# An adjacency also passed transposed: the K stage and the fill read it straight from SBUF

## The edit

The host passes `adjT`, the adjacency with its last two axes swapped, beside `adj`. Both TensorE transposes of W are gone. The slots become `turned` (6 slots of 128 x 1024, from `adjT`) and `plain` (2 slots, from `adj`), and the K stage is worked in place in `turned`: GpSimd adds `plain` to `turned`, VectorE multiplies that by the sigmoid, which ScalarE leaves in its PSUM bank, and sums the row degree in the same instruction; the degree factor is multiplied in when ScalarE and VectorE split to `khi` and `klo`, now with 1024 columns at once. The stationary is made once per graph (`kstat`). The fill reads `turned` in pieces of 128 x 1024. The stores of the output go to ScalarE's queue, the K stage stands behind groups 14 to 124, and the fill of the next graph begins at group 144.

```diff
-K_SPAN = (27, 136)
-FILL_AT, FILL_EVERY = 151, 3
-FILL2_EVERY, FILL3_AT, FILL3_EVERY = 2, 8, 4
+T_RING, W_RING, SPLITS = 6, 2, 3
+K_SPAN = (14, 124)
+FILL_AT = 144
+SWAP_AT = 5
+SUM_LEAD = 4
...
             def load_k(kb, u):
-                    sp.wait_ge(strip_turned, kb * CH + 2 * (u - 1))
-                sp.dma_start(stage[:, u % 2, :].rearrange("p (t m) -> p t m", m=P),
-                             adj[kb, h * H:(h + 1) * H, i * P:(i + 1) * P].rearrange("(t p) m -> p t m", p=P))\
+                free_slot(kb, u, first)     # waits for klo_ready or alo_ready of the slot's last user
+                sp.dma_start(turned[:, u % T_RING, :], adjT[kb, i * P:(i + 1) * P, h * H:(h + 1) * H])\
...
-                    nc.gpsimd.tensor_tensor(kraw[:, q % SIMS, :], tsum[:, q % SUMS, :], kraw[:, q % SIMS, :],
-                                            ALU.mult).then_inc(k_ready, 1)
+                    if q % 2 == 0:
+                        pool.wait_ge(summed, kb * KH + u + 1)
+                        pool.wait_ge(turned_loaded[u % T_RING], 16 * (per_slot[u % T_RING] * kb + u // T_RING + 1))
+                    half = turned[:, u % T_RING, o:o + CHUNK]
+                    nc.gpsimd.tensor_tensor(half, half, plain[:, u % W_RING, o:o + CHUNK], ALU.add)\
+                        .then_inc(tsum_ready, 1)
...
# ScalarE
+                    elif name == "sim":
+                        act.wait_ge(logits_ready, kb * CH + q + 1)
+                        nc.scalar.activation(bank[:, :], bank[:, :], ACT.Sigmoid,
+                                             scale=1.0 / U_SCALE ** 2).then_inc(sim_ready, 1)
+                    elif name == "split":
+                        act.wait_ge(deg_ready, kb * T + i + 1)
+                        if u >= SPLITS:
+                            act.wait_ge(k_used, kb * KH + u - SPLITS + 1)
+                        nc.scalar.activation(khi[:, u % SPLITS, :], turned[:, u % T_RING, :], ACT.Copy,
+                                             scale=dscale[:, i:i + 1]).then_inc(khi_ready, 1)
...
# VectorE
-                        nc.vector.tensor_tensor(tsum[:, q % SUMS, :], work[n.use[("strip", q)] % 2][:, :],
-                                                stage[:, 2 + u % 2, o:o + CHUNK], ALU.add).then_inc(tsum_ready, 1)
+                    elif name == "mul":
+                        dve.wait_ge(tsum_ready, kb * CH + q + 1)
+                        dve.wait_ge(sim_ready, kb * CH + q + 1)
+                        nc.vector.scalar_tensor_tensor(half, work[n.use[("logits", q)] % 2][:, :], 1.0, half,
+                                                       ALU.mult, ALU.mult,
+                                                       accum_out=kdeg[:, q // J, q % J:q % J + 1]).then_inc(k_ready, 1)
...
+                        nc.vector.scalar_tensor_tensor(klo[:, u % SPLITS, :], turned[:, u % T_RING, :],
+                                                       dscale[:, i:i + 1], khi[:, u % SPLITS, :],
+                                                       ALU.mult, ALU.subtract).then_inc(klo_ready, 1)
...
-                        nc.vector.scalar_tensor_tensor(alo[:, i, sl], kacc[f % J][:, :], A_SCALE, ahi[:, i, sl],
-                                                       ALU.mult, ALU.subtract).then_inc(alo_ready, 1)
+                        nc.vector.scalar_tensor_tensor(
+                            alo[part], turned[:, (KH + f) % T_RING, :].rearrange("p (t m) -> p t m", t=2),
+                            A_SCALE, ahi[part], ALU.mult, ALU.subtract).then_inc(alo_ready, 1)
...
# TensorE
-                        for k in range(TJ):
-                            o = ((q % 2) * TJ + k) * P
-                            mm = nc.tensor.transpose(bank[:, k * P:(k + 1) * P], stage[:, u % 2, o:o + P], ident[:, :])
...
-                        for k in range(TJ):
-                            o = k * 2 * P + (f % 2) * P
-                            mm = nc.tensor.transpose(kacc[f % J][:, k * P:(k + 1) * P], stage[:, s % 4, o:o + P],
-                                                     ident[:, :])
```

More of the change, by code:

```diff
@@ L25 @@
 LO = 2.0 ** 11
[L26 to L34, removed]
+T_NORM, T_CONV = 0, 4
+D_SCALE = 2.0 ** 7
+T_RING, W_RING, SPLITS = 6, 2, 3
+K_STAT = 3
 NORM_STEPS = 28
@@ L58 @@
         [(15, 17, 18, 20, 25), (17, 20, 21, 23, 28), (25, 27, 28, 30, 35), (33, 35, 36, 38, 42)]),
-    MESSAGES: (("fold", "rows"), [(15, 17), (17, 19), (25, 27), (31, 31)]),
+    MESSAGES: (("fold", "rows", "store"), [(15, 17, 20), (17, 19, 22), (25, 27, 30), (31, 31, 32)]),
 }
-K_SPAN = (27, 136)
-K_FOLDS = (137, 139, 143, 147)
-K_ROWS = (139, 141, 145, 147)
-K_STATS = (159, 160, 166, 166)
-FILL_AT, FILL_EVERY = 151, 3
-FILL2_EVERY, FILL3_AT, FILL3_EVERY = 2, 8, 4
+K_SPAN = (14, 124)
+K_FOLDS = (127, 133, 136, 139)
+K_ROWS = (129, 135, 138, 141)
+K_STATS = (147, 148, 157, 158)
+FILL_AT = 144
+SWAP_AT = 5
+SUM_LEAD = 4
 def k_steps():
-    steps = []
+    steps = [[] for _ in range(64 + SUM_LEAD + 8)]
+    for u in range(32):
+        steps[2 * u].append(("sum", u))
     for q in range(64):
[L77 to L81, removed]
+        steps[q + SUM_LEAD].append(("sim", q))
+        steps[q + SUM_LEAD + 1].append(("mul", q))
+    for i in range(16):
+        at = 4 * i + 4 + SUM_LEAD
+        steps[at] += [("deg", i, 0), ("deg", i, 1)]
+        steps[at + 1] += [("deg", i, 2), ("deg", i, 3)]
+        if i == 0:
+            steps[at].append(("kstat",))
+        for h in range(2):
+            steps[at + 2 + h].append(("split", 2 * i + h))
+            steps[at + 4 + h - (i == 15)].insert(0, ("kprod", 2 * i + h))
+    return steps
 def head_schedule():
@@ L91, in head_schedule @@
         steps.append(("rows", K_PRODUCT, c))
-    steps += [("fill", c, i) for c in (0, 1) for i in range(16)]
+    steps += [("fill", c, k) for c in (0, 1) for k in range(8)]
     return steps + [("stat", K_PRODUCT, c) for c in range(4)]
@@ L103, in body_schedule @@
                 behind[GROUPS * p + g].append((name, p, c))
-    for n in range(32):
-        at = n // FILL2_EVERY if n < 16 else FILL3_AT + (n - 16) // FILL3_EVERY
-        behind[at].append(("fill", 2 + n // 16, n % 16))
+    for n in range(16):
+        behind[n].append(("fill", 2 + n // 8, n % 8))
+    behind[SWAP_AT].append(("swap",))
     if more:
@@ L115, in body_schedule @@
             behind[K_STATS[c]].append(("stat", K_PRODUCT, c))
-        for n in range(32):
-            behind[FILL_AT + n // FILL_EVERY].append(("fill", n // 16, n % 16))
-    steps = [("swap",)]
+        for n in range(16):
+            behind[FILL_AT + n].append(("fill", n // 8, n % 8))
+    steps = []
     for p in range(5):
@@ L124, in body_schedule, with banks_freed @@
         steps += late
-    return steps
+    return banks_freed(steps)
+def banks_freed(steps):
+    ordered, users, moved = [], [], set()
+    for s in steps:
+        if s in moved:
+            continue
+        if s[0] == "sim" or is_post(s):
+            last = users[-2] if len(users) >= 2 else None
+            if last is not None and last[0] == "sim" and ("mul", last[1]) not in ordered:
+                ordered.append(("mul", last[1]))
+                moved.add(("mul", last[1]))
+            users.append(s)
+        ordered.append(s)
+    return ordered
 def is_norm(s):
@@ L212, in graph_stack @@
         alo = sb("alo", [P, T, N], F16)
[L214 to L220, removed]
+        turned = sb("turned", [P, T_RING, H])
+        plain = sb("plain", [P, W_RING, H])
+        khi = sb("khi", [P, SPLITS, H], F16)
+        klo = sb("klo", [P, SPLITS, H], F16)
+        stat = sb("stat", [P, 4, T, 2 * C], F16)
         xn = sb("xn", [P, T, C])
@@ L266, in graph_stack @@
         x_loaded = sem("x_loaded")
-        staged = [sem(f"slot_loaded{i}") for i in range(4)]
+        turned_loaded = [sem(f"turned_slot_loaded{i}") for i in range(T_RING)]
+        plain_loaded = [sem(f"plain_slot_loaded{i}") for i in range(W_RING)]
         stored = sem("out_stored")
@@ L303, in graph_stack @@
         block = ctx.enter_context(nc.Block())
+        per_slot = [len(range(k, KH + PIECES, T_RING)) for k in range(T_RING)]
         @block.sync
@@ L329, in load_a, with free_slot @@
-            def load_a(fb, n):
[L331 to L339, removed]
+            def free_slot(kb, n, first=False):
+                if n >= T_RING:
+                    last = n - T_RING
+                elif first:
+                    return
+                else:
+                    last, kb = (KH + PIECES - 1 - n) // T_RING * T_RING + n, kb - 1
+                if last < KH:
+                    sp.wait_ge(klo_ready, kb * KH + last + 1)
+                else:
+                    sp.wait_ge(alo_ready, kb * PIECES + last - KH + 1)
@@ L341, in _ @@
+            def load_a(fb, n):
+                c, k = n // (T // 2), n % (T // 2)
+                free_slot(fb, KH + n)
+                sp.dma_start(turned[:, (KH + n) % T_RING, :].rearrange("p (t m) -> p t m", t=2),
```

(101 more changed lines are left out.)

162 lines of the change are left out of this document (37 added, 125 removed).

## The program it belongs to

```python
h = relu(ln(x))
Ws = 0.5 * (W + swapaxes(W, -1, -2))
K = Ws * sigmoid(U @ U.T)                      # U is (2048, 16)
d = rsqrt(maximum(K.sum(-1), 1e-12))
x = x + w_scale * ((K * d[:, :, None] * d[:, None, :]) @ h)
h = relu(ln(x)); A = W + eye
x = x + (A @ h) / A.sum(2, keepdims=True)
h = relu(ln(x))                                # three graph convolutions
for Wm, Ws, b in layers:                       # relu after the first two
    h = W @ (h @ Wm.T) + h @ Ws.T + b
x = x + h
h = relu(ln(x))
x = x + (W / clip(W.sum(2, keepdims=True), 1)) @ h
```

## Baseline

| | before |
|---|---|
| time, median of 3 runs | 2899.53 us (2897.84 to 2902.75) |
| span of the profiled execution | 2892.8 us |
| PE busy | 2467.6 us (85%) |
| DVE busy | 2126.6 us (74%) |
| ACT busy | 1469.4 us (51%) |
| POOL busy | 1074.3 us (37%) |
| DMA queue 1 | 411.32 MB, 45.5% of 16 engines |
| chain that ended last | PE 54%, DVE 21%, issue 11%, DMA 5%, POOL 4% |

### Profiler output for the unedited kernel

One profiled execution on the slowest core, in us unless ns is written; L12 is line 12 of the kernel. 1 busy time (PEld: TensorE's weight loads), 2 busy tenths in 40 slices (PEclk: granted clock), 3 DMA queues, 4 the chain that ended last, 5 costly groups with the idle time before them and its releaser, 6 DMA issues.

```text
span 2892.8 us, 51421 instructions
## 1 busy us (share of the span) xinstructions
PE 2467.6 (85%) x12328; PEld 1268.3 (44%) x12328; DVE 2126.6 (74%) x4628; ACT 1469.4 (51%) x3298; POOL 1074.3 (37%) x1215
## 2 busy tenths in 40 slices
PE   4776899888988889888897889988899888988999
PEld 2334444354444544345443454435444354444543
DVE  4886777777877778877778677786777777787723
ACT  3664466354663556534565346644466355653411
POOL 4444344253443334333343344424344253443000
PEclk6777999999999999999999999999999999999999
DMA  4556445274552745436444454436455273542500
GB/s 127 175 175 191 146 153 160 87 224 127 161 155 71 229 132 166 141 120 188 146 150 131 142 178 146 154 110 189 133 161 160 74 237 119 159 159 80 176 1 8
DMA packets 474818, 415.22 MB, mean 144 GB/s; under 512 B 48482, under 2 KB 441698, under 8 KB 474466
## 3 DMA queue, kind: packets, MB, share of 16 engines
q1 hardware_dynamic: 474466, 411.32, 45.5%
HBM read 407.08 MB, written 4.19 MB: 142 GB/s over the span
## 4 chain that ended last, share of the span: by engine, by line
PE 54%; DVE 21%; issue 11%; DMA 5%; POOL 4%; ACT 3%; DVEq 1%; SPq 0%; ACTq 0%; POOLq 0%
PE pacc L928 25%; PE kacc L862 9%; PE work L852 8%; DMA stage<-in_adj 5%; PE kacc L878 4%; PE work L845 3%; DVE tsum L714 3%; PE work L907 3%; POOL kraw L436 2%; PE pacc L933 2%; DVE klo L654 2%; PE work L888 1%; DVE stat L789 1%; DVE alo L742 1%; DVE fold L749 1%
## 5 line engine op out<-in xcount | busy, mean ns | idle before, releaser
L436 POOL TENSOR_TENSOR kraw<-tsum,kraw 128x512 f32<-128x512 f32 x512 | 741.0, 1449 | 1165.9 <-DVE tsum L714 1164.8
L928 PE MATMUL pacc<-ahi,stat 128*128 128x512 f16 x2560 | 997.1, 389 | 29.8 <-DVE stat L789 14.2
L928 PE MATMUL pacc<-alo,stat 128*128 128x512 f16 x2560 | 993.6, 388 | 0.0
L714 DVE TENSOR_TENSOR tsum<-work,stage 128x512 f32<-128x512 f32 x512 | 352.3, 688 | 300.4 <-PE work L852 242.6
L852 PE MATMUL work<-ident,stage 128*128 128x128 f32 x2048 | 360.2, 302 | 197.9 <-DVE tsum L714 100.4
L479 ACT ACTIVATE kraw<-work 128x512 f32<-128x512 f32 x512 | 304.8, 595 | 391.7 <-PE work L845 207.7
L654 DVE SCALAR_TENSOR_TENSOR klo<-kraw,khi 128x512 f16<-128x512 f32 x512 | 470.9, 921 | 0.0
L460 ACT ACTIVATE khi<-kraw 128x512 f16<-128x512 f32 x512 | 319.5, 624 | 243.3 <-PE kacc L862 226.7
L507 ACT ACTIVATE ahi<-kacc 128x512 f16<-128x512 f32 x512 | 277.5, 596 | 259.9 <-PE kacc L878 258.3
L742 DVE SCALAR_TENSOR_TENSOR alo<-kacc,ahi 128x512 f16<-128x512 f32 x512 | 325.2, 684 | 113.3 <-ACT ahi L507 109.0
L928 PEld LDWEIGHTS pacc<-ahi,stat 128*128 128x128 f16 x2560 | 255.4, 100 | 313.5 <-issue 93.1
(11 more groups left out here) (109 smaller groups left out, 2206.1 us busy)
## 6 DMA issues: line engine op xcount, KB each, us to landing
stage<-in_adj SPq DMA_DIRECT2D x768, 512.0 KB, 4.6
xk<-in_x SPq DMA_DIRECT2D x8, 512.0 KB, 5.4
out<-xn SPq DMA_DIRECT2D x32, 128.0 KB, 4.0
tsum<-in_L_gnn_U SPq DMA_DIRECT2D x1, 128.0 KB
tsum<-in_L_gnn_Wm SPq DMA_DIRECT2D x3, 16.0 KB
tsum<-in_L_gnn_Ws SPq DMA_DIRECT2D x3, 16.0 KB
bcol<-in_L_gnn_b SPq DMA_DIRECT2D x3, 0.2 KB
tmp<-in_L_gnn_w_scale SPq DMA_DIRECT2D x1, 0.0 KB
```

Source lines behind the costliest of these rows:

```text
L436: nc.gpsimd.tensor_tensor(kraw[:, q % SIMS, :], tsum[:, q % SUMS, :], kraw[:, q % SIMS, :], ALU.mult).then_inc(k_ready, 1)
L714: nc.vector.tensor_tensor(tsum[:, q % SUMS, :], work[n.use[("strip", q)] % 2][:, :], stage[:, 2 + u % 2, o:o + CHUNK], ALU.add).then_inc(t ...
L928: mm = nc.tensor.matmul(bank[:, :], stat[:, STAT_SLOT[p], t, :], part[:, t, c * CHUNK:(c + 1) * CHUNK], start=(t == 0 and k == 0), stop=(t ...
```

## Forecast, written ahead of the run

The prediction took TensorE to bound the kernel before and VectorE the changed one, at 267 us per graph; 405 us of head and tail plus 7 x 267 gave 2274 us, stated as 2270 us, between 2140 and 2430.

## Measured

Run time went up by 10.6%.

The changed kernel takes 3206.95 us (median of 4 runs, 3204.1 to 3217.56), against 2898.69 us for the kernel before on the same chip. The ratio is 1.1058, with a 95% interval from 1.1021 to 1.1096: 10.6% slower, where 2270 us had been forecast.

The account below looks back on a forecast made before the run.

Parts of the forecast that it names:

- Where the change acts, TensorE binds: K stage and fill: TensorE is the limit, so nearly all of 80 us of transposes per graph lies on the path.
- VectorE becomes the limit: Whole graph: with TensorE down to some 228 us, VectorE's work of about 233 us per graph sets the pace.
- at 87% busy the period is about 267 us: Per graph: in-order waits on ScalarE's sigmoid and splits keep VectorE from being full, giving 267 us where 346.6 was measured.
- 266 less 18 and 13: VectorE per graph: page total 266 us, less 18 for statk, and klo falling from 59 to about 46 us.
- A slot is released only after GpSimd, VectorE, the degree chain, ScalarE and VectorE again, so that the K stage turns into one round trip per slot: K stage, strongest way to slower: over 8 us for each of 32 pieces, about 2950 us; slower had chance 0.02.
- The head's K stage and fill lose perhaps 60 us with the transposes: Program head: K stage and fill shorten by perhaps 60 us, taking head and tail together from 467 to 405 us.
- 308 less 80: TensorE per graph: 308 us of work less 80 us of removed transposes, leaving some 228 us.

## Looking back

### Why the prediction was wrong

**Main cause.** The changed K stage became a loop through its six slots, closed by the order of two loads on SyncE. The load of plain piece u stood behind the wait for the turned slot of piece u, which was free only when VectorE had split piece u-6; and that split stands only two or three schedule steps ahead of the row sum of piece u, while the load takes 5 us to land. ScalarE therefore idled 634.2 us before the row sums, 79 us per graph, with GpSimd and VectorE idle behind it. With the plain load merely issued ahead of the turned one the time fell from 3207 to 2997 us, and with that wait relaxed in another way, the split two steps earlier in the schedule, to 2952 us (a single run). That is 210 and 255 us of the 308 us of loss; in both the K stage fell from 236 to some 212 us per graph, and the second also shortened the part behind it by some 6 us per graph. The Trainium skill says on the page "DMA: Bandwidth & Descriptors", section "Anatomy of one DMA — SWDGE (gpsimd) path", that a DMA's semaphore wait is served by the issuing sequencer ahead of dispatch, not by the DMA engines. By that rule a load holds up what is issued behind it on the same engine. The section is on loads that GpSimd issues, but the trace agrees for these, which SyncE issues: the plain load is issued 0.63 us after the turned one, at 1344.21 against 1343.58, right after the split that ended at 1343.39, though its own slot had been free since 1337.96.

**"Where the change acts, TensorE binds", so that nearly all of the 80 us of transposes per graph lies on the path.** Half right, and this is the first step that failed. TensorE was 89% busy in the K stage (182.7 of 206 us), but a busy engine need not be the limit. In the kernel before with the transposes replaced by short matmuls, every wait kept, these rows of TensorE fell from 641 to 395 us, its busy total by 197 us and the time by 97 us, to 2801 us. Adding four idle transposes per logits matmul to the changed kernel with its plain load first put 363 us of such rows on TensorE, 222 us on its busy total and 135 us on the time. So 37 to 40% of the rows' time shows, or 50 to 60% of what the total moved. The rest is slack beside a second path, of which the runs show only that it is there; that it is the hand-overs from engine to engine in the K stage is argued. If the 37 to 40% held for all 641 us of transposes, removing them would be worth some 240 to 260 us, an estimate from these two runs; by the share of the totals it would be at most 390 us. Either is well below the 560 us of 80 us per graph.

**"VectorE becomes the limit", and "at 87% busy the period is about 267 us".** VectorE's work was sized well: 233 us per graph foreseen (its own terms, 266 less 18 and 13, give 235), 1923.5 / 8 = 240 us measured, with `klo` at 47 us for 46 and `alo` at 40 for 40. The mis-sized term was its utilisation, 62% of 387.9 us rather than 87%. That figure had no row behind it. It needed a loop-by-loop count of what each piece waits for, and even with the slot loop eased the K stage stays at 211 us, where its engines are busy 164 (TensorE), 136 (VectorE) and 113 us (ScalarE).

**"A slot is released only after GpSimd, VectorE, the degree chain, ScalarE and VectorE again, so that the K stage turns into one round trip per slot."** This was named as the strongest way to slower, with 2950 us, and given a chance of 2%. In the main it is what happened, though at a pace below its 8 us: 7.4 us per piece beside the groups (236 / 32), 6.3 us in the head. The time came out above its 2950 us because it left the part between two K stages out. What it also lacked was that the plain load was tied to the same slot. The ring seemed deep with six slots for 4 to 5 us of landing; counted in schedule steps from the split of piece u-6 to the sum of piece u, there were only two or three.

**"The head's K stage and fill lose perhaps 60 us with the transposes."** The head grew by 47 us (x of the second graph loaded at 322.1 us rather than 275.0). 17 us of that are the K stage, 200 us where it was 184, and this part goes back to the order of the loads: it took 156 us with the plain load first. The other 30 us lie behind it, 12 of them in longer norms on GpSimd.

**The part between two K stages was left out of the sum.** One graph's path goes from the last add through split and K product to the new rows, two norms of half the rows on GpSimd, the stationaries and the fill, the swap, the load of x, a norm of 30 us, and only then the first add. The trace has these one after the other, and they take 152.5 us where the kernel before had 119.8, some 220 us over seven graphs, as much as the wait for the plain load cost. Read off the trace, the last add (before: multiply) to the end of the K product went from 16 to 31 us, in part because the add now stands four schedule steps ahead of its logits, the constant that the 2952 us run cut to two: there it is 24 us. From there to the second rows of K from 7.5 to 20.6 us (the folds and rows stand behind groups 127 to 141, where they stood behind 137 to 147 in the kernel before), and the two norms from 34.5 to 46 us; the start of the next K stage came some 8 us sooner. This is why even the repaired kernel, with a K stage some 16 us shorter than before, is slower. Moving the stationaries back to the places they had gave 40 us on top of the shorter lead (2952 to 2912 us); loading x earlier, which brought the next K stage forward by only some 3.5 us per graph, gave 26 us (3207 to 3181 us). The spread of the K folds was not undone, so its share is only read, not shown.

**The clock.** The granted clock of TensorE fell from 0.937 to 0.828 of full speed while its busy share fell from 85% to 68%; the groups' matmuls took 428 ns in the mean after 389. So TensorE's own work shrank by less than foreseen, to 2190.6 / 8 = 274 us per graph where the forecast had 308 less 80, or 228: the two rows of the groups alone, with the same counts, went from 997.1 + 993.6 to 1096.0 + 1086.5 us. The 210 to 255 us that the two edits gave back did not come through the clock: 2997 and 2952 us were reached at 0.831 and 0.825. Work added to TensorE raised it to 0.865, and the time rose. What the low clock costs by itself was not isolated.

### What to carry to other kernels

Size a ring by counting the schedule steps between the release of a slot and the next use of anything loaded behind that release, against the landing time, not by the number of slots. And before sizing the gain of taking work off the busiest engine, follow one item around its whole loop over all engines: if that round is nearly as long as the busiest engine's time, only part of the gain is there to be had.

### What the runs showed of the hardware

GpSimd's small adds in the norm became slower with the same work. The rows of the norm's tree of adds, first of the kernel before and then of the changed kernel (durations min/median/max in ns):

```profile
L403 POOL TENSOR_TENSOR tsum<-tsum x264: 207/318/1281, 18.2 to 2676.1; 128x64 f32<-128x64 f32 x24, 128x16 f32<-128x16 f32 x24, 128x128 f32<-128x128 f32 x24, 128x32 f32<-128x32 f32 x24
```

```profile
L425 POOL TENSOR_TENSOR khi<-khi x264: 205/452/2870, 18.5 to 3006.3; 128x64 f32<-128x64 f32 x24, 128x16 f32<-128x16 f32 x24, 128x128 f32<-128x128 f32 x24, 128x32 f32<-128x32 f32 x24
```

The least time is the same, the median rose from 318 to 452 ns and the longest from 1281 to 2870 ns. What stretches them can be read from the changed kernel's timeline, here two adds of the same shape, each with what VectorE did beside it (start us, us):

```profile
1425.09 0.68 DVE L748 SCALAR_TENSOR_TENSOR fold<-kacc,fold 64x512 f32<-64x512 f32 x1
1425.28 0.21 POOL L425 TENSOR_TENSOR khi<-khi 128x16 f32<-128x16 f32 x1 [0.18 <-POOL khi L425]
...
1432.49 2.87 POOL L425 TENSOR_TENSOR khi<-khi 128x16 f32<-128x16 f32 x1 [0.18 <-POOL khi L425]
1432.94 2.34 DVE L740 SCALAR_TENSOR_TENSOR alo<-turned,ahi 128x1024 f16<-128x1024 f32 x2
```

The second add did not end before both fill instructions beside it had. Of the changed kernel's 32 adds of 128 x 8, 15 ran beside VectorE's fill (`alo<-turned,ahi`) for at least nine tenths of their time and took 962 to 965 ns; the other 17 touched no fill and took 205 to 208 ns. In the kernel before, 15 such adds ran as fully beside its fill (`alo<-kacc,ahi`) and took 207 to 211 ns. The changed kernel's fill reads both of its inputs from SBUF, 128 x 1024 at 1299 ns in the mean, where one input was in PSUM before. The Trainium skill's "GPSIMD Engine Reference", section "1. Specifications", says that GpSimd shares its SBUF interfaces with VectorE and contends with VectorE instructions that have two SBUF inputs. The rows agree with that: it is beside this instruction, and not beside the fill of the kernel before, that the adds take over four times as long. No run took the fill's second SBUF input away, and the new fill is also twice as wide, so that the 12 us per graph of longer norms come from the two inputs is argued and not shown. The trace also shows the reverse. VectorE's `xn<-tmp,xn` (line 763, 128 x 256 in float32, both inputs in SBUF) took 424 to 427 ns in all 18 cases in which GpSimd stood idle, and 591 to 607 ns once in each of seven graphs beside the norm's add of 128 x 128, which itself took 451 to 464 ns, hardly more than the 452 it took alone.
